# An audio tower with graph attention on one core: order of the lookups, unread products, sort steps per iteration, and where inverse roots are computed

## The chip, the cores and the metric

The kernel runs on one core of one Trainium2 chip. The metric is the device time of one execution in microseconds (us). TensorE has two clock levels, 1.2 and 2.4 GHz; the granted clock of a stretch is its share of full speed, so 0.50 is 1.2 GHz all along and 1.00 is 2.4 GHz. Engines are named as in the profile: PE is TensorE (PEld its weight loads), DVE is VectorE, ACT is ScalarE, POOL is GpSimd, SP is SyncE.

## What is computed

The reference, cut to what matters (16 sequences of 735 places after the convolution, 64 channels, 262144 edges between nodes):

```python
h = conv1d(x, cos(phases) * w_real - sin(phases) * w_imag)      # 16 taps
# a recurrent net on layernorm(h): 735 steps, two layers of 128
x = layernorm(h) @ in_W.T + in_b
for l in range(2):
    hs = scan(lambda s, b: tanh(s @ A[l].T + b), x @ B_W[l].T + B_b[l])
    x = layernorm(x + hs @ C_W[l].T + C_b[l] + x @ D_W[l].T + D_b[l])
h = h + x @ out_W.T + out_b
# graph attention over edges gates four experts, on z = layernorm(h)
e = leaky_relu(a_src[src] + a_dst[dst]);  alpha = softmax of e over the edges of each dst
g = top2_softmax(layernorm(segment_sum(hh[src] * alpha) + b_gat).mean(heads))
out = h + sum(g[ei] * (gelu(z @ W1[ei] + b1[ei]) @ W2[ei] + b2[ei]) for ei in range(4))
```

## The kernel before

**Three parts follow each other.** A pipeline of 56 iterations (i from -3 to 52) computes convolution, recurrent net and normalisations in chunks of 16 time steps. Beside it VectorE sorts the 262144 edge keys and finds, for each node, where its run of edges begins. Then a loop of 67 rounds gathers the source rows of the edges (GpSimd issues 1072 gathers, L674) and scans them, with the experts beside it. Last, the states at the run ends are gathered (L684) and merged.

**The pipeline.** An iteration has 16 slots j. In each slot TensorE makes one recurrent step of layer 0 and one of layer 1 (`step`, L1591, products of 16 columns), and ScalarE their tanh (L719), on which the next slot's steps wait. Behind the steps each slot has other products of 256 columns: mixes in slots 0 and 1 (L1623 to L1627), spreads of inverse roots over the partitions in slots 2, 7 and 8 (`spread`, L1658), variances in slots 3 to 5 (`variance`, L1639), inputs in slots 6 and 7 (L1604, L1606), convolution taps in slots 9 to 15 (L1672), attention rows in slot 12 (L1700), output in slot 13 (L1685). All engines work through lists written out by hand, in order.

**Inverse roots.** In slot 6 VectorE writes the seeds for four normalisations at once (`seeds`, L1235 and L1237). Twelve steps of Newton's method follow, each waiting for the one before. In iterations before `SORTED_IN`, which is 32, GpSimd makes them (L603 to L611, in a loop of its own over `NEWTON`). From iteration 32 on VectorE makes them in slot 7 (`roots`, L1242 to L1250). The last step waits for the spreads of slots 7 and 8, which read the old roots. TensorE needs the new roots in slot 2 of the next iteration. VectorE then applies roots in `normed`: slots 3 and 4 (L1275, L1265), slots 9 and 10 (L1275, L1278). ScalarE's centring of layer 1 in slot 9 (L756) waits for the `normed` of slot 9, and the tanh of slot 10 stands behind it.

**What VectorE does beside it.** `sort_and_search` is a generator; `advance` takes pieces of it between the pipeline's instructions. `QUOTA` says in which slots of an iteration a piece may stand (11 of 16; before iteration 0 in each slot), and `PHASES` where it pauses for TensorE. The pieces are: sort steps (two tensor_tensor of 1024 columns per comparison; after every such phase 4 groups of transposes); then for k from 0 to 7 the lookups (`below`, `onehot`, products of samples on TensorE, `line`, L955 to L978), which say in which line of 32 sorted keys a run may begin; k 0 to 3 are half one (the runs of destinations), 4 to 7 are half two. Then the lane keys, `post(0)` to `post(3)` on the lines loaded for half one, the places (`place`, L1052), lane numbers, and `post(4)` to `post(7)`.

**GpSimd after its roots** issues in this order: the lines of k 0 to 3 (`windows`, L639, 23 indirect DMAs each), waits for the places, 60 scatters of starts (L647), the lines of k 4 to 7 (L639), 32 more starts (L647), the first rows (L663), the loop's gathers (L674).

**Unread products.** `fill` (L1584) issues products whose result nobody reads. Ten stand in slot 2 of the iterations in `FULL_LOAD`; single ones stand in slots with a step and nothing else.

```python
QUOTA = [1, 1, 1, 0, 0, 1, 0, 0, 0, 1, 1, 1, 1, 1, 1, 1]
NEWTON = range(-2, NCH + 6)
FULL_LOAD = (0, 6, 16, 28, 40)
on_gpsimd = lambda i: i < SORTED_IN
```

Of the kernel before, what the change touches and what calls it, by code (L numbers as in the profile page):

```python
# [11 lines left out]
def audio_tower_program(nc, x_t, params, edges, out):  # L12
# [30 lines left out]
    STEPS = 16  # L43
    W = STEPS * B
    NCH = TP // STEPS
# [31 lines left out]
    with ctx:  # L77
# [210 lines left out]
        s_pol = sem("gpsimd_root_step")  # L288
# [31 lines left out]
        s_lbc = sem("lane_numbers_spread")  # L320
        s_st = sem("starts_scattered")
# [80 lines left out]
        FULL_LOAD = (0, 6, 16, 28, 40)  # L402
# [9 lines left out]
        QUOTA = [1, 1, 1, 0, 0, 1, 0, 0, 0, 1, 1, 1, 1, 1, 1, 1]  # L412
# [6 lines left out]
        for k in range(8):  # L419
            PHASES += [("v", 2)]  # L420
            for _ in GROUPS:
                PHASES += [("s", 1), ("v", 3)]
            PHASES += [("v", 2)]
        PHASES += [("v", 4 + 17), ("gap", 4), ("v", 10 + 2), ("s", 1), ("v", 9), ("gap", 2), ("v", 17), ("gap", 4), ("v", 1)]

        def plan():
# [29 lines left out]
        on_gpsimd = lambda i: i < SORTED_IN  # L456
# [6 lines left out]
        def _(sp):  # L463
# [39 lines left out]
            rows_out(28)  # L503
# [53 lines left out]
        def _(pool):  # L557
# [36 lines left out]


            roots_by = Steps(pool, s_pol)
            X0, X1, X2, X3 = [nw[:, k, :] for k in range(4)]
            for i in NEWTON:
                if not on_gpsimd(i):
                    continue  # L600
                pool.wait_ge(s_seed, 2 * (i + 3))
                for k, (a, b) in enumerate(ROOT_STEPS):
                    roots_by.link(pool.tensor_tensor(out=X2, in0=X1, in1=X1, op=ALU.mult))  # L603
                    roots_by.link(pool.tensor_tensor(out=X2, in0=X2, in1=X0, op=ALU.mult))  # L604
                    roots_by.link(pool.tensor_scalar(X2, X2, a, b, ALU.mult, ALU.add))  # L605
                    if k < 2:
                        roots_by.link(pool.tensor_tensor(out=X1, in0=X2, in1=X1, op=ALU.mult))  # L607
                for k in range(4):
                    if through(f"n{k}", i):
                        pool.wait_ge(s_rb[k], through(f"n{k}", i))  # L610
                pool.tensor_tensor(out=X3, in0=X2, in1=X1, op=ALU.mult).then_inc(s_new, 1)  # L611
# [211 lines left out]
        def _(dve):  # L823
# [10 lines left out]
            def sort_and_search():  # L834
# [184 lines left out]
                for k in range(4):  # L1019
                    yield from post(k)  # L1020
# [90 lines left out]
                for k in range(4, 8):  # L1111
                    yield from post(k)
# [723 lines left out]
```

## Time and profile before

| what | us |
|---|---|
| median of 3 runs (lowest, highest) | 3242.92 (3217.89, 3283.48) |
| the profiled execution | 3233.22 |
| its span in the profile | 3231.5 |
| seeds of iteration -2 / 5 / 32 / 45 start at | 75.12 / 242.46 / 855.73 / 1260.62 |
| first start scattered (places known) | 1359.86 |
| first gather of the loop | 1600.62 |

The span is what lies between the first and the last instruction; 1.7 us of the execution lie outside it. The third row cuts the pipeline where an iteration's seeds begin, so that a stretch from seeds to seeds is one iteration. In the rows below "x" counts instructions, "[a <-b]" is the idle time before an instruction and what ended it, and an fp32 product has two rows on PE.

### The profile page before, as it was taken

To read this page: it belongs to the slowest core of one execution; us is meant where nothing else is said; L and a number is where in the kernel's file an instruction comes from. 1 tells how busy PE (TensorE), PEld (TensorE's weight loads), DVE (VectorE), ACT (ScalarE), POOL (GpSimd) and SP (SyncE) were. 2 spreads that over 40 slices of the span, in tenths; PEclk is the share of its full clock that TensorE was granted. 3 is DMA by queue.
4 is the path that set the end of the run, shared out by engine and by line. 5 is a ranking of instruction groups with operands and counts; after the bars stand their busy time and mean duration, and the time that the engine had idled before them with its cause. 6 is when DMAs were issued, how large, how long until landed. Compare 5 with 4: busy or idle time off the path is not lost.

```text
span 3231.5 us, 31288 instructions
## 1 busy us (share of the span) xinstructions
PE 1925.7 (60%) x7954; PEld 1447.4 (45%) x7954; DVE 1484.0 (46%) x4192; ACT 825.2 (26%) x2506; POOL 1955.3 (61%) x1880
## 2 busy tenths in 40 slices
PE   2699999999999999700077667776777600000000
PEld 1477877778777777500054444544445400000000
DVE  8965667567643444601033333333333333333377
ACT  0133555445433333100023323233223300000000
POOL 2754565446334500177777777777777777777783
PEclk8667999889766765555555555555555555555555
DMA  4360000000000000000011111111111111111321
GB/s 123 129 252 1 2 2 2 2 2 2 29 6 7 9 1 1 6 4 13 11 32 29 31 32 31 29 32 31 32 30 29 31 22 19 18 19 18 126 76 24
DMA packets 123486, 104.36 MB, mean 32 GB/s; under 512 B 73824, under 2 KB 111999, under 8 KB 118143
## 3 DMA queue, kind: packets, MB, share of 16 engines
q1 hardware_dynamic: 70047, 72.80, 6.9%
q0 software_dynamic: 46288, 16.33, 6.0%
q10 hardware_dynamic: 7056, 14.02, 1.2%
q8 instruction: 52, 0.85, 0.1%
q14 instruction: 43, 0.35, 0.0%
HBM read 41.52 MB, written 61.57 MB: 32 GB/s over the span
## 4 chain that ended last, share of the span: by engine, by line
POOL 34%; PE 27%; DVE 15%; issue 12%; DMA 9%; ACT 1%; DVEq 0%; POOLq 0%; SPq 0%; ACTq 0%
POOL gathered L674 19%; DMA gathered<-node_rows,ix_st 9%; PE bank L1591 8%; PE bank L1672 5%; POOL ends L684 4%; POOL area L639 3%; PE bank L1658 3%; PE bank L1639 3%; POOL starts L647 2%; POOL ring L604 2%; PE bank L1623 2%; POOL ring L603 1%; POOL ring L605 1%; POOL ring L607 1%; DVE add L1345 1%
## 5 line engine op out<-in xcount | busy, mean ns | idle before, releaser
L674 POOL DMA_INDIRECT gathered<-node_rows,ix_st x1072 | 1085.8, 1013 | 341.5 <-issue 305.2
L1591 PEld LDWEIGHTS bank<-ring,params 128*128 128x128 f32 x2940 | 531.3, 233 | 168.6 <-ACT ring L719 91.8
L719 ACT ACTIVATE ring<-bank,cols 128x16 f32<-128x16 f32 x1472 | 371.4, 273 | 650.2 <-PE bank L1591 632.3
L1591 PE MATMUL bank<-ring,params 128*128 128x16 f32 x2940 | 494.1, 281 | 29.1 <-ACT ring L719 27.4
L1326 DVE TENSOR_TENSOR sc_e<-gathered,fil 128x32 f32<-128x32 f32 x134 | 29.4, 220 | 845.5 <-DMA gathered<-node_rows,ix_st 845.5
L1756 PE MATMUL bank<-XT,params 128*128 x368 | 217.4, 695 | 219.7 <-ACT area L794 219.7
L603 POOL TENSOR_TENSOR ring<-ring 128x256 f32<-128x256 f32 x102 | 105.3, 1033 | 353.4 <-DVE ring L1237 348.1
L1672 PE MATMUL bank<-XT,wr 128*128 128x256 f32 x736 | 304.2, 519 | 25.1 <-DVE ring L1235 20.5
L639 POOL DMA_INDIRECT area<-keys,line x184 | 198.5, 1079 | 189.0 <-DVE line L978 134.1
L1761 PE MATMUL bank<-params,area 128*128 128x64 f32 x736 | 253.2, 448 | 29.5 <-ACT area L794 29.5
L1770 PE MATMUL bank<-ident,lane_mg 128*128 128x128 f32 x8 | 2.1, 441 | 442.9 <-DVE lane_mg L1369 442.9
L647 POOL DMA_INDIRECT starts<-rows,place x92 | 90.9, 988 | 268.5 <-DVE place L1052 240.7
L1763 PE MATMUL bank<-params,ones 1*128 1x64 f32 x736 | 252.2, 444 | 0.0
L1756 PEld LDWEIGHTS bank<-XT,params 128*128 128x128 f32 x368 | 94.5, 318 | 319.2 <-ACT area L794 319.2
L1761 PEld LDWEIGHTS bank<-params,area 128*128 128x128 f32 x736 | 184.3, 310 | 100.3 <-issue 62.4
L1763 PEld LDWEIGHTS bank<-params,ones 1*128 1x128 f32 x736 | 183.1, 308 | 43.4
L1770 PEld LDWEIGHTS bank<-ident,lane_mg 128*128 128x128 f32 x8 | 1.8, 327 | 443.1 <-DVE lane_mg L1369 443.1
L776 ACT ACTIVATE pex<-arg 128x64 f32<-128x64 f32 x134 | 34.4, 256 | 605.1 <-DVE arg L1337 605.1
L1672 PEld LDWEIGHTS bank<-XT,wr 128*128 128x128 f32 x736 | 152.2, 246 | 33.5 <-issue 26.3
L1658 PE MATMUL bank<-ring,select 128*128 128x256 f32 x368 | 143.2, 499 | 40.2 <-POOL ring L611 40.2
L1700 PE MATMUL bank<-wg,XT 64*128 64x24 f32 x184 | 37.9, 328 | 194.4 <-DVE XT L1278 194.4
L684 POOL DMA_INDIRECT ends<-states,place x92 | 123.5, 1342 | 35.2 <-issue 27.7
(377 smaller groups left out, 3348.2 us busy)
## 6 DMA issues: line engine op xcount, KB each, us to landing
states<-lane_src SPq DMA_DIRECT2D x24, 1024.0 KB, 25.5
gathered<-node_rows,ix_st POOLq DMA_INDIRECT x1072, 2.4
states<-dump SPq DMA_DIRECT2D x136, 96.0 KB, 2.0
experts_out<-area ACTq DMA_DIRECT2D x47, 256.0 KB
XT<-experts_out SPq DMA_DIRECT2D x3, 2944.0 KB, 10.5
starts<-lane_src SPq DMA_DIRECT2D x4, 1024.0 KB, 7.1
area<-keys,line POOLq DMA_INDIRECT x184, 2.4
area<-experts_out SPq DMA_DIRECT2D x1, 2944.0 KB, 24.2
```

The source lines that it names most:

```text
L603: roots_by.link(pool.tensor_tensor(out=X2, in0=X1, in1=X1, op=ALU.mult))
L639: pool.indirect_dma_start(win[:, k % 4, n, :], None, keys_lines, bass.IndirectOffsetOnAxis(ap=line[:, k, n:n + 1], axis=0), bounds_check=l ...
L647: pool.indirect_dma_start(starts_d, bass.IndirectOffsetOnAxis(ap=place[:, 0, b:b + 1], axis=0), rows[:, b, HEADS + F:ROW], None, bounds_ch ...
L674: pool.indirect_dma_start(G[:, k, u, :], None, table, bass.IndirectOffsetOnAxis(ap=ix_st[:, k, u:u + 1], axis=0), bounds_check=last_node, ...
L684: pool.indirect_dma_start(ends[:, b, :], None, states_d, bass.IndirectOffsetOnAxis(ap=place[:, 1, b:b + 1], axis=0), bounds_check=last_pla ...
L719: act.activation(hs[l][:, c % 3, j * B:(j + 1) * B], bank[STEP_BANK[l][c % 2]][:, j * B:(j + 1) * B], ACT.Tanh, bias=cols[:, B_B + l:B_B + ...
L1591: mm(bank[STEP_BANK[l][c % 2]][:, j * B:(j + 1) * B], aw[:, l, :], before_, start=False, stop=True, skip_group_check=True)\
L1658: mm(to, select[:, k, :], nw[:, 3, :], start=True, stop=True).then_inc(s_rb[k], 1)
L1672: last = mm(bank[2][:, 0:W], wr[:, tap, :], XT[:, c * W + 2 * tap * B:c * W + 2 * tap * B + W], start=(tap == 0), stop=(tap == TAPS // 2 - 1))
L1756: mm(bank[e][:, 0:W], w1s[:, e, :], XT[:, ds(c * W, W)], start=True, stop=True).then_inc(s_hidp, 1)
L1761: mm(bank[4 + q][:, e * C:(e + 1) * C], hid[:, e, q * P:(q + 1) * P], w2s[:, e, :], start=True, stop=False)
L1763: last = mm(bank[4 + q][:, e * C:(e + 1) * C], ones[0:1, :], b2row[:, e * C:(e + 1) * C], start=False, stop=True)
```

## The change

- Roots: the loop of GpSimd goes, and VectorE makes the roots in slot 7 of all iterations.
- `QUOTA` lets a piece stand in 12 slots of 16: slots 4 and 8 are new, slot 14 goes. The stretch with a piece in every slot lasts to the end of iteration 4 (8 iterations where there were 3). `SORTED_IN`, the iteration in which the sort ends, becomes 27.
- Order: lookups 0 to 3, lane keys, lookups 4 and 5, a pause of 32 slots, `post` 0 to 3, places, lane numbers, lookups 6 and 7, a pause to the end of the pipeline, `post` 4 to 7. The lookups get three empty pieces each, which leave slots free.
- Unread products: five (in place of ten in five iterations) in slot 2 of 37 iterations: 0 to 9, the odd ones from 11 to 27, and 28 to 45.
- A semaphore (`lane_numbers_compared`) lets TensorE's lookups 6 and 7 wait until the lane numbers have been read out of the bank they share. SyncE sends the rows of 26 chunks, where it was 28, before it shifts the run starts.

```diff
-        FULL_LOAD = (0, 6, 16, 28, 40)
-        QUOTA = [1, 1, 1, 0, 0, 1, 0, 0, 0, 1, 1, 1, 1, 1, 1, 1]
+        QUOTA = [1, 1, 1, 0, 1, 1, 0, 0, 1, 1, 1, 1, 1, 1, 0, 1]
-        for k in range(8):
-            PHASES += [("v", 2)]
-            for _ in GROUPS:
-                PHASES += [("s", 1), ("v", 3)]
-            PHASES += [("v", 2)]
-        PHASES += [("v", 4 + 17), ("gap", 4), ("v", 10 + 2), ("s", 1), ("v", 9), ("gap", 2), ("v", 17), ("gap", 4), ("v", 1)]
+        def pick(ks):
+            phases = []
+            for k in ks:
+                phases += [("v", 5), ("gap", 1)]
+                for _ in GROUPS:
+                    phases += [("s", 1), ("v", 3)]
+                phases += [("v", 2)]
+            return phases
+        PHASES += pick(range(4)) + [("v", 4)] + pick((4, 5)) + [("gap", 32), ("v", 17), ("gap", 4), ("v", 10 + 2), ("s", 1), ("v", 9)]
+        PHASES += pick((6, 7)) + [("gap", 128), ("v", 17), ("gap", 4), ("v", 1)]
-                        room = QUOTA[at % STEPS] if at >= 3 * STEPS else 1
+                        room = QUOTA[at % STEPS] if at >= 8 * STEPS else 1
-        on_gpsimd = lambda i: i < SORTED_IN
-            rows_out(28)
+            rows_out(26)
-            for i in NEWTON:
-                if not on_gpsimd(i):
-                    continue
-                pool.wait_ge(s_seed, 2 * (i + 3))
...
-                pool.tensor_tensor(out=X3, in0=X2, in1=X1, op=ALU.mult).then_inc(s_new, 1)
-                    if j == 7 and i in NEWTON and not on_gpsimd(i):
+                    if j == 7 and i in NEWTON:
                         roots(i)
+                for k in (4, 5):
+                    yield from pick(k)
                 for k in range(4):
                     yield from post(k)
...
+                for k in (6, 7):
+                    yield from pick(k)
                 for k in range(4, 8):
                     yield from post(k)
-                    if i in FULL_LOAD and j == 2:
-                        fill(10, i, j)
+                    if j == 2 and 0 <= i < NCH and (i < 10 or i > SORTED_IN or i % 2):
+                        fill(5, i, j)
```

**Place one: VectorE in iteration 16.** L1235 and L1237 are the seeds; L1275 and L1278 apply roots in slots 9 and 10 (`normed`); L913 and L916 are sort steps. Before:

```order
L1265 TENSOR_TENSOR ring<-XT,bank 64x256
L916 TENSOR_TENSOR keys_a<-keys_b 128x32x32
L1235 TENSOR_SCALAR ring<-bank 128x256
L1237 TENSOR_SCALAR ring<-ring 128x256
L1275 TENSOR_TENSOR ring<-ring,bank 128x256
L913 TENSOR_TENSOR keys_b<-keys_a 128x64x16
L1278 TENSOR_TENSOR XT<-XT,bank 64x256
L916 TENSOR_TENSOR keys_b<-keys_a 128x64x16
```

The same place in the change, from the last four of the twelve root steps (L1239 to L1247) that now stand between the seeds and slot 9; the `normed` are L1272 and L1275 here, the sort steps L899 and L902:

```order
L1239 TENSOR_TENSOR ring<-ring 128x256
L1240 TENSOR_TENSOR ring<-ring 128x256
L1241 TENSOR_SCALAR ring<-ring 128x256
L1247 TENSOR_TENSOR ring<-ring 128x256
L899 TENSOR_TENSOR keys_b<-keys_a 128x64x16
L1272 TENSOR_TENSOR ring<-ring,bank 128x256
L902 TENSOR_TENSOR keys_b<-keys_a 128x64x16
L1275 TENSOR_TENSOR XT<-XT,bank 64x256
```

Twelve root steps and one sort step (slot 8) have come between the seeds and the `normed` of slot 9.

**Place two: TensorE in slots 1 and 2 of iteration 17.** L1591 (L1595 in the change) are the recurrent steps, L1623 and L1627 (L1627 and L1631) mixes, L1658 (L1662) spreads. Before:

```order
L1591 MATMUL bank<-ring,params 128x16 x2
L1623 MATMUL bank<-ring,params 128x256
L1627 MATMUL bank<-ring,params 128x256
L1591 MATMUL bank<-ring,params 128x16 x2
L1658 MATMUL bank<-ring,select 128x256 x2
L1591 MATMUL bank<-ring,params 128x16 x2
```

And in the change:

```order
L1627 MATMUL bank<-ring,params 128x256
L1631 MATMUL bank<-ring,params 128x256
L1588 MATMUL bank<-zeros,mean 128x256 x5
L1595 MATMUL bank<-ring,params 128x16 x2
L1662 MATMUL bank<-ring,select 128x256 x2
```

Five unread products stand ahead of the recurrent steps of slot 2.

**Place three: VectorE where lookup 3 ends.** L978 (L967 in the change) writes the line numbers. Before, lookup 4 (L955, L957) follows, and the places (L1052) come behind the seeds of iteration 49:

```order
L978 TENSOR_TENSOR line<-counted,line_f 128x23
L1292 SCALAR_TENSOR_TENSOR XT<-bank,cols,XT 128x256
L955 TENSOR_SCALAR area<-area,row 128x2944
L957 SCALAR_TENSOR_TENSOR area<-area,row 128x2944
L965 TENSOR_TENSOR area<-bank,node_id 128x384
```

In the change the lane keys (L980) follow, and the places (there L1046) come behind the seeds of iteration 44:

```order
L967 TENSOR_TENSOR line<-counted,line_f 128x23
L980 TENSOR_SCALAR lane_src<-keys_a 128x2048
L1232 TENSOR_SCALAR ring<-bank 128x256
L1234 TENSOR_SCALAR ring<-ring 128x256
L1239 TENSOR_TENSOR ring<-ring 128x256
```

The places have moved up by five iterations.

## Rows read from the trace of the kernel before

**Rows 1.** The page, granted clock in 40 equal slices of the span

```profile
PEclk8667999889766765555555555555555555555555
```

**Rows 2.** Stretches of the program: us, busy time of each engine, granted clock, DMA, GB/s

```profile
75.12:242.46 167.34, 135.61 (x475) 104.41 (x475) 134.53 (x111) 42.46 (x151) 115.53 (x84) 0.63 0.45 184
242.46:855.73 613.27, 593.36 (x3352) 477.71 (x3351) 401.31 (x432) 304.36 (x1134) 325.44 (x325) 0.91 0.02 5
855.73:1260.62 404.89, 383.27 (x1816) 302.85 (x1816) 173.85 (x367) 138.52 (x516) 106.03 (x92) 0.67 0.03 5
1359.86:1599.27 239.41, 13.50 (x36) 7.53 (x34) 29.27 (x82) 3.07 (x10) 183.36 (x184) 0.51 0.06 9
1600.62:3037.00 1436.38, 697.09 (x1936) 475.39 (x1936) 492.25 (x2688) 305.96 (x593) 1087.45 (x1074) 0.50 0.17 27
```

**Rows 3.** Timeline of POOL, from the places to the loop: start us, us

```profile
1359.86 1.02 POOL L647 DMA_INDIRECT starts<-rows,place  x1 [240.74 <-DVE place L1052]
...
1437.34 1.05 POOL L639 DMA_INDIRECT area<-keys,line  x1 [0.30 <-issue]
...
1599.27 1.05 POOL L663 DMA_INDIRECT first_rows<-node_rows,first_u  x1 [0.30 <-issue]
```

**Rows 4.** Single iterations, seeds to seeds, as in rows 2

```profile
75.12:99.66 24.54, 8.53 (x22) 5.15 (x22) 24.20 (x21) 2.21 (x4) 17.71 (x12) 0.64 0.00 0
635.87:656.59 20.72, 20.06 (x124) 16.36 (x123) 17.69 (x19) 10.82 (x43) 13.43 (x12) 1.00 0.01 2
584.86:614.67 29.81, 29.81 (x133) 24.27 (x133) 10.04 (x14) 12.41 (x44) 8.35 (x12) 0.68 0.01 1
986.66:1021.08 34.42, 32.28 (x139) 24.91 (x138) 15.00 (x29) 10.84 (x40) 22.38 (x19) 0.60 0.06 9
1051.21:1077.77 26.56, 24.14 (x147) 19.52 (x147) 11.41 (x29) 10.00 (x38) 18.04 (x18) 0.81 0.08 12
```

**Rows 5.** PE alone around falls of the clock, iterations 33, 39 and 44

```profile
890.26:897.70 7.44, 5.53 (x36) 1.00 0.00 0
897.70:918.20 20.50, 20.50 (x83) 0.50 0.01 2
1077.77:1085.50 7.73, 6.32 (x48) 1.00 0.01 2
1085.50:1095.70 10.20, 10.20 (x35) 0.50 0.07 9
1232.89:1242.50 9.61, 7.70 (x58) 1.00 0.01 3
1242.50:1290.00 47.50, 47.50 (x192) 0.50 0.00 0
```

**Rows 6.** Waits of PE between 860 and 1290 us, longest first

```profile
PE bank L1591 <- ACT ring L719: 18.5, 10, 2.4
```

**Rows 7.** Timeline of iteration 39, from seeds to the step that waits

```profile
1077.77 0.42 DVE L1235 TENSOR_SCALAR ring<-bank 128x256 f32<-128x256 f32 x1 [1.80 <-issue]
...
1083.21 0.43 DVE L1250 TENSOR_TENSOR ring<-ring 128x256 f32<-128x256 f32 x1
...
1083.55 0.41 DVE L1275 TENSOR_TENSOR ring<-ring,bank 128x256 f32<-128x256 f32 x1
...
1084.00 0.47 ACT L756 ACTIVATE ring<-bank,cols 128x256 f32<-128x256 f32 x1 [1.82 <-DVE ring L1275]
...
1084.69 0.62 PE L1591 MATMUL bank<-ring,params 128*128 128x16 f32 x4 [1.41 <-ACT ring L719]
```

**Rows 8.** Timeline of PE: a stop in iteration 20, roots on GpSimd

```profile
577.01 2.07 PE L1658 MATMUL bank<-ring,select 128*128 128x256 f32 x4 [3.65 <-POOL ring L611]
```

**Rows 9.** Steps of roots on POOL and of the sort on DVE, ns min/median/max

```profile
L604 POOL TENSOR_TENSOR ring<-ring x102: 722/1585/1745, 77.5 to 844.1; 128x256 f32<-128x256 f32 x102
...
L900 DVE TENSOR_TENSOR keys_b<-keys_a x11: 1219/1233/1665, 384.9 to 788.3; 128x1024 f32<-128x1024 f32 x11
```

**Rows 10.** Timeline of PE: ten unread products in iteration 40

```profile
1099.14 4.48 PE L1584 MATMUL bank<-zeros,mean 128*128 128x256 f32 x20
```

More of the change, by code:

```diff
@@ L287, in audio_tower_program @@
         s_seed = sem("root_seeds_ready")
-        s_pol = sem("gpsimd_root_step")
         s_new = sem("roots_ready")
@@ L320, in audio_tower_program @@
         s_lbc = sem("lane_numbers_spread")
+        s_lread = sem("lane_numbers_compared")
         s_st = sem("starts_scattered")
@@ L593, in _ @@
                       allow_small_or_imprecise_dtypes=True).then_inc(s_query, 1)
-            roots_by = Steps(pool, s_pol)
-            X0, X1, X2, X3 = [nw[:, k, :] for k in range(4)]
-            for i in NEWTON:
-                if not on_gpsimd(i):
-                    continue
-                pool.wait_ge(s_seed, 2 * (i + 3))
[L602 to L610, printed above, removed]
-                pool.tensor_tensor(out=X3, in0=X2, in1=X1, op=ALU.mult).then_inc(s_new, 1)
             none = pool.alloc_register("none")
@@ L950, in sort_and_search, with pick @@
                 dve.wait_ge(s_query, 1)
-                for k in range(8):
+                def pick(k):
                     r, pc = k // 4, k % 4
@@ L956, in sort_and_search @@
                     yield
+                    yield
                     dve.scalar_tensor_tensor(out=onehot[:, :], in0=queries[:, :], scalar=row8[:, 0, k:k + 1],
                                              in1=below[:, :], op0=ALU.is_gt, op1=ALU.mult).then_inc(s_oh, 1)
+                    yield
+                    yield
                     yield
@@ L980, in sort_and_search @@
                     yield
+                for k in range(4):
+                    yield from pick(k)
                 keys_l = KEYS[1 - SORTED]
@@ L1098, in sort_and_search @@
                                              op0=ALU.is_equal, op1=ALU.mult))
-                did(dve.scalar_tensor_tensor(out=later[:, :], in0=first_row_b, scalar=dfl[:, 0:1], in1=before[:, :],
-                                             op0=ALU.is_equal, op1=ALU.mult))
+                dve.scalar_tensor_tensor(out=later[:, :], in0=first_row_b, scalar=dfl[:, 0:1], in1=before[:, :],
+                                         op0=ALU.is_equal, op1=ALU.mult).then_inc(s_lread, 1)
                 me.last()
+                dve.wait_ge(s_lread, 1)
                 did(dve.tensor_scalar(eq_last[:, :], eq_last[:, :], -1.0, -NONE, ALU.add, ALU.mult))
@@ L1109, in sort_and_search @@
                 yield
+                for k in (6, 7):
+                    yield from pick(k)
                 for k in range(4, 8):
@@ L1552, in turns_and_picks, with pick @@
                 pe.wait_ge(s_te, 14 * 4)
-                for k in range(8):
+                def pick(k):
                     pe.wait_ge(s_oh, k + 1)
@@ L1563, in turns_and_picks @@
                         yield
-                pe.wait_ge(s_sd, 8 * len(GROUPS))
+                for k in range(6):
+                    yield from pick(k)
+                pe.wait_ge(s_sd, 6 * len(GROUPS))
                 pe.wait_ge(s_lidx, 1)
@@ L1569, in turns_and_picks @@
                 yield
+                pe.wait_ge(s_lread, 1)
+                for k in (6, 7):
+                    yield from pick(k)
             side = turns_and_picks()
```

## The prediction

> **What bounds the kernel now.** I read the page first for the clock, then the stretches of the program, then the chain from the places to the loop, and last single iterations. The loop of gathers and the merge behind it (from 1600.62 us to the end) are not touched [rows 2], so the question is when the loop may start. Its start is set by GpSimd: it has idled 240.74 us when the places come at 1359.86, then issues 60 starts, 92 line loads and 32 starts without a pause, and reaches the first rows at 1599.27 [rows 3]. So 239.4 us of issue hang on the places, and the places are a piece of the pipeline: they come some 99 us after the seeds of iteration 45, at 1260.62 [rows 2, 3]. What counts is how long the iterations are, and in which one the places stand.
>
> The iterations come in two kinds [rows 2]. In 242.46 to 855.73 (iterations 5 to 31, roots on GpSimd) one lasts 613.27/27 = 22.7 us at a granted clock of 0.91. In 855.73 to 1260.62 (32 to 44, roots on VectorE) one lasts 404.89/13 = 31.1 us at 0.67; the page shows the same in its slices 11 to 15 [rows 1]. VectorE is busy for 0.43 of that time, so its amount of work isn't what costs. Single iterations say what does: 20.72 us at full clock, 29.81 at 0.68, 34.42 at 0.60 [rows 4]. It is the clock.
>
> And the clock falls because of where VectorE makes the roots. In iteration 39 the seeds start at 1077.77, the last root step at 1083.21, `normed` of slot 9 at 1083.55; ScalarE's L756 has waited 1.82 us for it, the tanh stands behind L756, and TensorE stops for 1.41 us [rows 7]. Up to 1085.50, 7.7 us after the seeds, the clock is 1.00, and then it is 0.50 for 10.2 us. Iterations 33 and 44 are the first and the last of ten that come to their seeds at full clock, and in all ten it falls within 10 us of the seeds (7.4, 7.7 and 9.6 in the three shown) [rows 5]. TensorE's waits for the tanh in this stretch are just ten, 18.5 us in all, mean 1.85, longest 2.4 [rows 6]. The other three iterations come to their seeds at half clock and have no stop, since TensorE's slots then last longer than VectorE's chain. With roots on GpSimd there is no such wait in the middle of an iteration: GpSimd works until slot 2 of the next. That is late at times (TensorE stops for 3.65 us at 577.01 [rows 8], and the next iteration takes 29.81 [rows 4]), but the mean stays 22.7.
>
> **Roots on VectorE in all iterations.** Iterations 5 to 31 get the form of 32 to 44, and I take the pace of the latter for them, corrected:
> - 31.1 us is the start.
> - The lookups' products on TensorE go and the sort's transposes come. I set them against each other.
> - The stop grows: slot 8 now holds a sort step between the roots and `normed` of slot 9, 1.23 us with GpSimd idle [rows 9]. So it is 1.85 + 1.2 = 3.1 us in place of 1.85, and is surely no milder for the clock.
> - The unread products, below: +0.5 on the mean of these iterations.
> - The iterations of the end of the first kind had lookups whose long VectorE pieces stood side by side; spacing these takes some away, say 0.8.
>
> That is 31.1 + 1.2 + 0.5 - 0.8 = 32.0 us for an iteration, and I use it for 5 to 44. The bounds of this term: if the clock never fell, an iteration would be 20.7 [rows 4] + 3.1 + 1.5 for unread products = 25.3. If it came to half clock and stayed, it would be near 36: in 34.42 at 0.60 some 6.9 us are at full clock, 2 of them a stop, the other 27.5 carry the remaining three quarters or so of the work [rows 4], and 27.5/0.77 is 36.
>
> Iterations 5 to 31: 27 x 32.0 = 864 for 613, **+251 us**. Iterations 32 to 44: 13 x 32.0 = 416 for 405, **+11**.
>
> **More sort steps at the start.** Iterations -2 to 4 took 167.34 us [rows 2] and now hold 16 pieces each. The first of them was VectorE's alone: busy 24.20 of 24.54 us for 16 sort steps and seeds [rows 4], or 1.47 a sort step with GpSimd beside it. With GpSimd idle a step takes 1.22 to 1.23 [rows 9]: 16 x 1.23 = 19.7, seeds and roots 5.8 [rows 7], two `normed` 0.8: 26.3 us. Five of these and two (3 and 4, with both layers at work) at 31 make 193, **+26**. The gain beside it is the contention that goes: GpSimd's L604 takes 0.72 us alone and 1.59 at the median [rows 9]. The Trainium skill says why (SBUF — State Buffer, section "Who interferes with whom"): a VectorE instruction with two SBUF inputs and a GpSimd instruction that reads SBUF exclude each other. The trace agrees, 0.72 against 1.59 us. If the steps stayed at 1.47 us, five iterations would take 30 us each, and the sum would be 19 us higher.
>
> **Unread products.** Ten take 4.48 us at full clock [rows 10], so five take 2.2, and 4.4 at half. There are 37 times five where there were five times ten. They stand in slot 2, after the dense slots 0 and 1, where the clock mostly comes back anyway, and far from the stop in slots 9 to 11. The ten of iteration 40 did not keep its clock up: it fell as in the others. Their full price would be 2.2 to 4.4 an iteration that has them; they give back perhaps half where they bring the clock back sooner. I count +1.5 at full clock, and +0.5 over what is in the 31.1 on the mean of 5 to 31, where two thirds have them. Bounds: -3 (they save the iterations that never come back) to +3.5.
>
> **Order.** Places stand behind the seeds of iteration 44, where they stood behind those of 49. This is the real gain: they were 99.2 us after the seeds of 45 [rows 2, 3] and are now about 8 before them, **-107**. Behind them GpSimd's list is the same: 239.4 us [rows 3]. The lines of lookups 6 and 7 are known in iterations 47 and 49, and GpSimd asks for them 77 + 60 = 137 us after the places, in iteration 50 or so: no wait. The rows for its last 32 starts need the pipeline's end, in iteration 52, some 150 us after the places; it asks after 197. The line loads that held VectorE inside the pipeline now stand behind it, which nothing on GpSimd's chain waits for. Semaphore and `rows_out`: nothing.
>
> **Sum.** +26 + 251 + 11 - 107 = +181 (I use 180). The profiled execution took 3233 us (span 3231.5 and 1.7 around it), 10 below the median of 3243, which spreads by 65. 3233 + 180 = 3413 us.
>
> **Rivals.**
> - *The clock holds.* For it: only 1.41 us of waiting were needed for a fall, and unread products are the remedy for an idle TensorE. Against it: ten falls in ten, and the products aren't in the slots that fall. Then the seeds of 45 are at 75 + 5 x 26.3 + 2 x 27 + 40 x 25.3 = 1272, the places at 1264, 96 earlier: 3137 us, faster. This is the case on the other side; it decides below (1368 - 268)/40 = 27.5 us an iteration. The Trainium skill (TensorE: Matmul & The Clock Gate, "Why this matters for your kernels") warns of idle gaps between bursts of matmuls that are longer than those seen here; by that rule stops of 1.4 to 3.1 us would leave the clock alone, and this rival would win. The trace differs: the clock fell behind a stop of 1.41 us.
> - *It holds in part*: products in slot 2 bring the clock back a slot or two sooner, and some stops pass. At 28.5 us an iteration the seeds of 45 are at 268 + 1140 = 1408, the places at 1400, +40: 3273 us, no difference.
> - *It stays at half clock in most iterations*, as iteration 36 nearly was (34.42 us at 0.60 [rows 4]): 36 x 40 = 1440, places at 1700, +340: 3573 us.
> - *The change only moves slack*: if GpSimd's list, not the places, set the loop, nothing would move. Its 240.74 us of idling [rows 3] exclude it.
>
> **How the numbers follow.** Forecast 3413: 0.72. Clock holds, 3137: 0.07. Holds in part, 3273: 0.11. Mostly half clock, 3573: 0.10. The forecast's own spread is 1.5 us an iteration over 40, some 60 us either way, and 20 for the rest; towards the neighbours I go to 3300 and 3530. A measurement of this kernel can tell about 2% from no change. Slower by over 2% (above 3308): 0.82; within: 0.11; faster: 0.07.
>
> **What would show it.** In the profile after: seeds of iterations 5 to 44 some 32 us apart; a granted clock near 0.65 from slice 3 to slice 19; a TensorE wait for the tanh of about 3 us in each iteration, and the fall just behind it; the first start at about 1540 us and the first gather at 1780; from there to the end the same 1631 us; no POOL rows before the line loads; early iterations of 26 us on a busy VectorE. I am wrong if the clock is 1.00 over several iterations on end with roots on VectorE, or if GpSimd waits for lines or rows behind the places.

## The result and the profile after

The change made the kernel slower by 4.6%: 3381.33 us, median of 4 runs (3370.27 to 3386.01), a ratio of 1.0462 (95% interval 1.0381 to 1.0544) to the kernel before. Forecast were 3413 us, with a range from 3300 to 3530. Ratios leave out runs over 1.5% above the fastest of their kernel (fast runs are compared with fast ones), here two of the kernel before, whose median over all four is 3260.97.

The profiled execution took 3381.92 us (span 3380.2), 148.7 more than the one before. The page of the changed kernel, POOL's busy tenths and the granted clock in 40 slices of 84.5 us:

```profile
POOL 1000000000003540017777777777777777777783
PEclk8667777777776776775555555555555555555555
```

The clock had a stretch of 9s and 8s before, in slices 5 to 10 [rows 1]. Now it has none: from slice 2 on no slice is above 7. POOL is empty from there until its line loads in slice 13. The stretches of the changed kernel, cut at the seeds of iterations -2, 5, 32 and 45 as in [rows 2] (us, busy time of PE, PEld, DVE, ACT, POOL, granted clock, DMA, GB/s), and last the loop with all behind it:

```profile
75.12:256.02 180.90, 139.73 (x517) 108.77 (x517) 172.46 (x222) 42.44 (x152) 0.00 (x0) 0.68 0.41 170
256.02:1098.90 842.88, 781.58 (x3564) 620.46 (x3563) 479.35 (x769) 310.69 (x1134) 29.73 (x25) 0.74 0.02 4
1098.90:1515.42 416.52, 388.75 (x1781) 307.74 (x1780) 154.63 (x351) 137.20 (x516) 92.13 (x81) 0.72 0.03 4
1750.00:3380.20 1630.20, 697.70 (x1938) 475.92 (x1938) 629.60 (x2949) 309.84 (x602) 1210.39 (x1165) 0.50 0.17 34
```

Iterations 5 to 31 take 842.88/27 = 31.2 us each, where they took 22.7. VectorE is busy for 479 of 843 us, so again it isn't its amount of work. Iterations 32 to 44 take 32.0. The timeline of POOL, from the places to the first gather (with one instruction of VectorE, L944, that is needed below), answers to [rows 3]:

```profile
1500.97 1.02 POOL L633 DMA_INDIRECT starts<-rows,place  x1 [235.24 <-DVE place L1046]
...
1578.90 3.27 DVE L944 SCALAR_TENSOR_TENSOR area<-area,row 128x2944 bf16<-128x2944 f32 x1
...
1579.27 3.76 POOL L633 DMA_INDIRECT starts<-rows,place  x1 [0.30 <-issue]
...
1748.56 1.05 POOL L649 DMA_INDIRECT first_rows<-node_rows,first_u  x1 [0.30 <-issue]
1749.91 1.01 POOL L660 DMA_INDIRECT gathered<-node_rows,ix_st  x1 [0.30 <-issue]
```

It has the same form as before: GpSimd idles for the places, then issues without a pause. The first start comes 14.4 us before the seeds of 45 (1515.42), where it came 99.2 us behind them. From it to the first rows GpSimd needs 247.6 us, where it needed 239.4: four of the scatters took 2.1 to 3.8 us (the slowest is the L633 that starts at 1579.27) and not 0.98. All four run beside the wide instructions of lookups 6 and 7 on VectorE: two beside L941 (1.75 us each, from 1531.85 and 1574.52), two beside L944 (3.28 and 3.27 us, from 1533.64 and 1578.90). Each ends only 0.1 to 0.9 us behind that instruction. The change has put these two lookups behind the places; before, the scatters had no lookup beside them.

So the 148.7 us are made of: iterations -2 to 4, 180.90 - 167.34 = +13.6; iterations 5 to 31, +229.6; iterations 32 to 44, +11.6; place of the places, -14.4 - 99.2 = -113.7 (from unrounded times); GpSimd's list, +8.2; from the first gather on, -0.6.

One iteration shows how the 229.6 come about. The timeline of iteration 12 of the changed kernel, start, us, then the instruction, answers to [rows 7]:

```profile
480.08 0.42 DVE L1232 TENSOR_SCALAR ring<-bank 128x256 f32<-128x256 f32 x1
...
485.52 0.43 DVE L1247 TENSOR_TENSOR ring<-ring 128x256 f32<-128x256 f32 x1
485.87 1.22 DVE L902 TENSOR_TENSOR keys_a<-keys_b 128x1024 f32<-128x1024 f32 x1
487.00 0.41 DVE L1272 TENSOR_TENSOR ring<-ring,bank 128x256 f32<-128x256 f32 x1
...
487.45 0.47 ACT L742 ACTIVATE ring<-bank,cols 128x256 f32<-128x256 f32 x1 [3.96 <-DVE ring L1272]
...
488.14 0.66 PE L1595 MATMUL bank<-ring,params 128*128 128x16 f32 x4 [3.56 <-ACT ring L705]
```

Seeds at 480.08, last root step at 485.52, then the sort step of slot 8 (L902, 1.22 us), and only then `normed` (L1272). ScalarE's centring has waited 3.96 us for it. The tanh stands behind the centring, and TensorE stops for 3.56 us. PE alone, ahead of the fall and behind it (us, busy, clock, DMA, GB/s):

```profile
480.08:488.60 8.52, 4.96 (x32) 1.00 0.01 2
488.60:505.70 17.10, 17.10 (x54) 0.50 0.01 1
```

The clock is 1.00 up to 0.5 us after the stop and 0.50 for the next 17.1 us, in which PE doesn't idle at all. That is the picture of [rows 5]. In iterations 5 to 44 the granted clock falls in 34 of 40, each time between 1.9 us ahead of the end of a stop and 2.6 us behind it. Iterations 5, 17 and 18 keep it at 1.00 and take 25.1, 21.5 and 24.1 us; 10, 16 and 20 begin at half clock and have no stop of 0.5 us. TensorE's waits for the tanh between 256 and 1500 us (in all, times, longest) number 35 (34 of 1.8 us or more, and one of 0.5), with a mean of 2.46 us:

```profile
PE bank L1595 <- ACT ring L705: 86.2, 35, 3.8
```

### The profile page after: what moved, and what is told of

Read it like the earlier page. It is cut to its first block, busy times and chain, and to the rows that moved or that the text cites. A ratio compares the mean times of both kernels' runs of the same rounds, so it can differ in the third digit from the quotient of the medians.

```text
span 3380.2 us, 31816 instructions
## 1 busy us (share of the span) xinstructions
PE 2120.8 (63%) x8224; PEld 1597.3 (47%) x8224; DVE 1578.8 (47%) x4600; ACT 830.3 (25%) x2506; POOL 1527.5 (45%) x1472
## 4 chain that ended last, share of the span: by engine, by line
PE 29%; POOL 27%; DVE 21%; issue 12%; DMA 9%; ACT 2%; DVEq 1%; POOLq 0%; SPq 0%
POOL gathered L660 18%; DMA gathered<-node_rows,ix_st 9%; PE bank L1595 8%; PE bank L1676 7%; POOL ends L670 4%; POOL starts L633 3%; PE bank L1588 3%; POOL area L625 3%; PE bank L1627 2%; DVE keys_a L868 2%; DVE ring L1240 2%; DVE ring L1239 2%; DVE keys_b L868 2%; PE bank L1643 2%; PE bank L1662 1%
## 5 line engine op out<-in xcount | busy, mean ns | idle before, releaser
L1595 PEld LDWEIGHTS bank<-ring,params 128*128 128x128 f32 x2940 | 562.0, 247 | 249.3 <-ACT ring L705 167.3
L1595 PE MATMUL bank<-ring,params 128*128 128x16 f32 x2940 | 526.1, 293 | 97.8 <-ACT ring L705 97.3
L1676 PE MATMUL bank<-XT,wr 128*128 128x256 f32 x736 | 358.3, 601 | 25.5 <-DVE ring L1232 20.9
L633 POOL DMA_INDIRECT starts<-rows,place x92 | 98.2, 1068 | 263.0 <-DVE place L1046 235.2
L1272 DVE TENSOR_TENSOR ring<-ring,bank 128x256 f32<-128x256 f32 x92 | 38.4, 418 | 373.8 <-PE bank L1662 373.6
L1676 PEld LDWEIGHTS bank<-XT,wr 128*128 128x128 f32 x736 | 178.8, 287 | 37.0 <-issue 26.9
L1588 PE MATMUL bank<-zeros,mean 128*128 128x256 f32 x420 | 138.9, 484 | 2.7 <-ACT ring L711 2.7
## 6 DMA issues: line engine op xcount, KB each, us to landing
area<-experts_out SPq DMA_DIRECT2D x1, 2944.0 KB, 23.8
```

Source lines behind the costliest of these rows:

```text
L633: pool.indirect_dma_start(starts_d, bass.IndirectOffsetOnAxis(ap=place[:, 0, b:b + 1], axis=0), rows[:, b, HEADS + F:ROW], None, bounds_ch ...
L1588: mm(bank[2][:, 0:W], mean128[:, :], zeros[:, :], start=True, stop=True)
L1595: mm(bank[STEP_BANK[l][c % 2]][:, j * B:(j + 1) * B], aw[:, l, :], before_, start=False, stop=True, skip_group_check=True)\
L1676: last = mm(bank[2][:, 0:W], wr[:, tap, :], XT[:, c * W + 2 * tap * B:c * W + 2 * tap * B + W], start=(tap == 0), stop=(tap == TAPS // 2 - 1))
```

## The experiments

The theory: late work of VectorE between seeds and `normed` makes ScalarE's centring late, which makes the tanh late, and the short stop of TensorE costs the clock. Rivals: the cost is in another part of the change (order, unread products, slot 8), or in what the root steps take from VectorE.

**Roots back on GpSimd, all else as changed.** The loop of GpSimd from before is put back for the iterations before 27:

```diff
+        on_gpsimd = lambda i: i < SORTED_IN
-                    if j == 7 and i in NEWTON:
+                    if j == 7 and i in NEWTON and not on_gpsimd(i):
```

> The changed kernel with the roots back on GpSimd in iterations before 27. Theory (VectorE's roots stop TensorE in slot 10, and the clock falls behind each stop): iterations 5 to 26 go from about 31 us to 23 to 24, 28 to 44 stay near 32, the places come some 165 us earlier (about 1335 us) and the time is about 3215 us. Rival (the fives of unread products and the denser sort steps are what costs): the roots matter little, the time stays above 3330 us.

Measured: 3262.58 us (3248.98 to 3294.02), 1.0052 (1.0019 to 1.0085) of the kernel before. The stretches, iterations 5 to 26 and 27 to 44, of this kernel:

```profile
257.98:808.07 550.09, 531.56 (x2851) 428.37 (x2850) 346.39 (x365) 253.66 (x934) 282.80 (x264) 0.87 0.01 2
808.07:1394.53 586.46, 547.87 (x2493) 432.46 (x2492) 219.72 (x491) 189.86 (x716) 121.78 (x105) 0.71 0.03 8
```

and of the changed kernel:

```profile
256.02:938.41 682.39, 632.24 (x2851) 502.36 (x2850) 414.13 (x628) 257.63 (x934) 0.00 (x0) 0.74 0.01 2
938.41:1515.42 577.01, 538.09 (x2493) 425.84 (x2492) 219.86 (x492) 190.26 (x716) 121.86 (x105) 0.72 0.04 8
```

With the same PE instructions (x2851), iterations 5 to 26 take 25.0 us instead of 31.0. So 119 of the 3381 us are the roots of the sort stage; the rest of the change comes out even. The time was expected 48 us lower: iterations 5 to 26 were to take 23 to 24 us and took 25.0, which is 22 to 44 of them. Six stops of TensorE for GpSimd's roots (13.7 us in all, longest 3.7) stand in them, and five of their seven falls of the clock are at such a stop. Beside the kernel before, the sum is this. The places are 114 us earlier within the pipeline than in the kernel before (14.5 us ahead of the seeds of 45 and not 99.2 behind them). Three stretches take that back: iterations 5 to 26 are 45 us longer than before (550.1 against 505.0), those from 27 to 31 58 us longer (166.6 against 108.3) because the sort ends in 27 and GpSimd stops making roots there, and 32 to 44 15 us longer. The early iterations and GpSimd's list add some 22.

**GpSimd makes roots until iteration 34.** As above with `i < 35`, to see whether that last reading holds.

> As e1_gpsimd_roots, but GpSimd makes the roots up to iteration 34 and not only to 26. Theory: iterations 27 to 34, which took 33 us with roots on VectorE, take 24 to 27; the places come about 55 us earlier, the time is about 3205 us. Rival (the lookups, not the roots, make iterations from 28 on slow): within 20 us of 3262.

Measured: 3200.31 us (3184.17 to 3220.18), 0.9863 (0.9777 to 0.9948), as expected. Iterations 27 to 31, whose lookups and places stand as in the run above, in this run:

```profile
822.63:931.70 109.07, 108.01 (x715) 88.49 (x714) 44.32 (x82) 51.91 (x200) 47.80 (x60) 1.00 0.04 12
```

109.1 us at full clock, 21.8 an iteration, where the same iterations with roots on VectorE took 166.6. In the lookups, too, it is the place of the roots, at 11.5 us an iteration. Iterations 5 to 26 are the same in both kernels and took 567.6 us here and 550.1 there: 17 us in such a stretch can differ from one execution to the next.

**The roots alone, in the kernel before.** The other way round:

```diff
-        on_gpsimd = lambda i: i < SORTED_IN
+        on_gpsimd = lambda i: False
```

> The kernel before with one edit: roots on VectorE in all iterations. Theory: iterations 5 to 31 go from 22.7 to about 31 us at a granted clock near 0.7, the places come about 220 us later, the time is about 3460 us. Rival (roots cost only their own stop of 1.4 to 1.9 us an iteration): 27 x 1.9 = 50 us, about 3295 us.

Measured: 3418.22 us (3362.49 to 3421.11). Its four runs spread by 59 us, so no ratio is given: three took 3417 to 3421, the profiled one (3419.28) among them, and one took 3362.49, which is still 114 us above the 3248.91 that the kernel before took beside it. Iterations 5 to 31, and TensorE's waits for the tanh over the same stretch:

```profile
236.64:1010.24 773.60, 741.30 (x3353) 587.68 (x3352) 488.71 (x756) 311.28 (x1134) 1.19 (x1) 0.74 0.01 3
```

```profile
PE bank L1591 <- ACT ring L719: 30.5, 19, 2.6
```

The iterations go from 22.7 to 28.7 us. I had expected about 40 us more in all, 100 more than the shortest run. 19 stops, 30.5 us in all and 1.6 at the mean, without the sort step of slot 8, go with 773.6 - 613.3 = 160 us, at a clock of 0.74 where it was 0.91. Some of the 160 belongs to this execution: iterations 32 to 44, whose instructions are those of the kernel before, took 436.0 us in it and not 404.9. That roots alone cost over 100 us stands in all four runs; the 160 stands in one profile of a long one. And one stop passed without a fall. Iteration 11 of this profile, and its one wait:

```profile
414.65:437.20 22.55, 20.74 (x133) 16.66 (x132) 14.60 (x25) 12.05 (x44) 0.00 (x0) 1.00 0.01 2
PE bank L1591 <- ACT ring L719: 1.8, 1, 1.8
```

**The stop without the roots.** Is it the stop, or what root steps take from GpSimd, ScalarE or memory? In the kernel before, GpSimd keeps the roots and VectorE gets 15 steps in slot 7 that change nothing and wait for each other:

```diff
+                    if j == 7 and on_gpsimd(i) and i in NEWTON:
+                        spare_work()
```

> The kernel before, roots on GpSimd up to iteration 31 as there, but in those iterations VectorE makes 15 steps in slot 7 that change nothing (each multiplies a spare stretch by 1, some 0.3 us and in a chain, 5 us in all). Theory (what counts is that VectorE comes late to its normed of slot 9, whatever keeps it): stops of TensorE and falls of the clock as with roots on VectorE, iterations 5 to 31 at 28 to 32 us, time 3390 to 3480 us. Rival (it is the roots' own path, new roots that come late, that costs): iterations near 23 to 24 us, time under 3310 us.

Measured: 3574.96 us (3552.09 to 3590.19), 1.1017 (1.0937 to 1.1097). That is about 100 us more than expected: the iterations took 34.0 us and not 28 to 32, and a spare step took 0.66 us at the median and not some 0.3. The spare steps, iterations 5 to 31, and the waits in them:

```profile
L1256 DVE TENSOR_SCALAR ends<-ends x510: 277/656/780, 76.9 to 1164.7; 128x240 f32<-128x240 f32 x170
...
265.19:1184.44 919.25, 790.22 (x3353) 625.94 (x3353) 598.61 (x837) 312.34 (x1134) 200.78 (x325) 0.69 0.01 3
```

```profile
PE bank L1599 <- ACT ring L719: 114.1, 24, 6.8
PE bank L1557 <- ACT keys_b L710: 9.8, 2, 4.9
PE bank L1557 <- ACT keys_a L710: 4.9, 1, 4.9
```

34.0 us an iteration, with the roots where they were, stops of 4.8 us at the mean and no wait for GpSimd's roots in the list. A late VectorE is enough; its being late with roots isn't needed.

**The centring moved out of the way.** If ScalarE's centring of layer 1 stands in slot 11 and not 9, the tanh of slots 10 and 11 stand ahead of it and don't wait for `normed`. All else is the changed kernel, roots on VectorE throughout:

```diff
-                    if j in (8, 9):
-                        l = j - 8
+                    if j in (8, 11):
+                        l = (j - 8) // 3
```

> The changed kernel, but ScalarE centres layer 1 in slot 11 and not 9, so that the tanh of slots 10 and 11 no longer stand behind VectorE's normed of slot 9; all work is the same. Theory: the stops go and with them most falls of the clock; iterations 5 to 44 take 24 to 26 us at a clock over 0.9, the places come at about 1260 us, the time is about 3140 us. Rival (the clock falls because VectorE's roots lengthen the iteration anyway, wherever TensorE waits): the wait moves to another slot, iterations stay near 31 us and the time within 40 us of 3380.

Measured: 3214.58 us (3197.04 to 3232.97), 0.9889 (0.9821 to 0.9957): between the two expectations. Its longest waits from 256 to 1340 us tell why:

```profile
PE bank L1704 <- DVE XT L1275: 47.9, 22, 3.4
...
PE bank L1595 <- ACT ring L705: 2.5, 2, 1.5
```

The wait for the tanh is gone (2.5 us), and the next one has taken its place: the attention rows of slot 12 wait for the second `normed`. The iterations took 27.6 us at the mean and not 24 to 26, so the stop that moved kept the time some 75 us above what was expected. From iteration 29 to 37 the kernel alternates: one iteration at 22.0 to 22.4 us and clock 1.00, the next at 32.7 and 0.74. The waits alternate with it: the even ones have a stop of 3.4 us for the second `normed`, the odd ones have none of 0.5 us. Why only each second one has it isn't taken apart.

**That wait moved as well.** In addition the attention rows go from slot 12 to 14, their copy from 13 to 15, and no sort step stands in slots 8 and 9:

```diff
-        QUOTA = [1, 1, 1, 0, 1, 1, 0, 0, 1, 1, 1, 1, 1, 1, 0, 1]
+        QUOTA = [1, 1, 1, 0, 1, 1, 0, 0, 0, 0, 1, 1, 1, 2, 1, 1]
-                    if j == 13:
+                    if j == 15:
...
-                if j == 12:
+                if j == 14:
                     done += attention_rows(i)
```

> The changed kernel with both waits for VectorE moved out of the way: ScalarE centres layer 1 in slot 11, the attention rows go from slot 12 to 14 (their copy from 13 to 15), and no sort or lookup piece stands in slots 8 and 9 (two in slot 13). Roots on VectorE as in the change. Theory (stops of TensorE drop the clock, VectorE's roots as such don't): falls mostly gone, iterations 5 to 44 at 23 to 25 us and a clock over 0.9, places at about 1240 us, time about 3110 us. Rival (a kernel whose VectorE makes the roots can't keep the clock): falls as in the change, time above 3220 us.

Measured: 3075.42 us (3074.35 to 3085.74), 0.9463 (0.9398 to 0.9529), 35 us below what was expected. Iterations 5 to 26, then 27 to 42 and into 43, and the waits from 255 to 1240 us:

```profile
255.12:846.98 591.86, 566.10 (x2842) 448.41 (x2841) 421.56 (x639) 253.17 (x930) 1.17 (x1) 0.82 0.02 5
...
846.98:1197.00 350.02, 349.10 (x2273) 282.99 (x2273) 198.63 (x434) 165.93 (x644) 109.23 (x92) 1.00 0.04 7
```

```profile
PE bank L1627 <- ACT rows L753: 19.5, 12, 2.1
```

Here is the proof from the other side. With all roots on VectorE and no stop in the lookups, 350 us pass at a clock of 1.00 with iterations of 21.2 to 22.6 us, against 32.0. In the sort stage twelve falls stay. Ten of them stand at the mix of slot 0 (L1627), which now waits up to 2.1 us for the late copy of slot 15; two at waits for the tanh of 0.9 and 1.2 us. Iterations 43 and 44, behind the 350 us, are the other exception: the clock falls in both, with no longer stop than this:

```profile
1194.98:1240.01 45.03, 44.16 (x233) 35.09 (x232) 27.02 (x75) 19.32 (x76) 27.83 (x24) 0.89 0.05 5
PE bank L1595 <- ACT ring L705: 0.4, 1, 0.4
```

So a stop isn't the only thing that can cost the clock; what did it there stays open.

**The copy one slot earlier.** Attention rows in slot 13, their copy in 14, two pieces in slot 15:

```diff
-        QUOTA = [1, 1, 1, 0, 1, 1, 0, 0, 1, 1, 1, 1, 1, 1, 0, 1]
+        QUOTA = [1, 1, 1, 0, 1, 1, 0, 0, 0, 0, 1, 1, 1, 1, 1, 2]
```

> e5_no_stop with its one wait that is left taken away: there the copy of the attention rows in slot 15 stands behind a square that waits for VectorE, and TensorE stops 2.1 us for it in slot 0, 13 times, with a fall behind each. Here attention rows are in slot 13, their copy in slot 14, and the second piece is in slot 15. Theory: the 11 or so falls of iterations 7 to 25 go, iterations 5 to 26 take 22 to 23.5 us where they took 26.9, the time is about 3000 us. Rival (the falls of the sort are due to its amount of VectorE work, 12 sort steps and the roots): falls stay, the time is 3050 to 3090 us.

Measured: 3066.45 us (3065.13 to 3072.09), 0.9449 (0.9382 to 0.9516), the fastest of all and 9 us below the run before it. Theory had said about 3000; the time lies in the range of the rival, 3050 to 3090. Iterations 5 to 26, and the waits from 256 to 1207 us:

```profile
256.46:802.04 545.58, 526.60 (x2851) 421.11 (x2850) 421.26 (x638) 252.85 (x934) 1.17 (x1) 0.89 0.02 6
```

```profile
PE bank L1595 <- ACT ring L705: 18.0, 13, 3.1
PE bank L1546 <- DVE keys_a L873: 1.6, 1, 1.6
...
PE bank L1546 <- DVE keys_b L873: 1.1, 1, 1.1
```

The wait of L1627 is gone, and the iterations took 24.8 us, down from 26.9. Eight falls remain in the sort stage, seven at waits for the tanh of 0.9 to 3.1 us and one at the wait of 1.1 us of a transpose (L1546); the transpose's wait of 1.6 us, in iteration 13, had no fall. What makes the tanh late there I haven't taken apart; that no stop is left in the sort stage was the false assumption. The rival, that it is the amount of VectorE's work in the sort which keeps the falls, isn't excluded: that work may be what makes the tanh late. And of the 46 us that iterations 5 to 26 gained, 20 reach the end in these two profiles: iterations 27 to 44 took 405.0 us for 393.0, with a new fall in 36, and the places come 18.8 us ahead of the seeds of 45 (first start at 1188.17), where they came 34.8 ahead (1205.18).

**A free slot 8.** In the changed kernel the sort step of slot 8 goes to slot 14, nothing else:

```diff
-        QUOTA = [1, 1, 1, 0, 1, 1, 0, 0, 1, 1, 1, 1, 1, 1, 0, 1]
+        QUOTA = [1, 1, 1, 0, 1, 1, 0, 0, 0, 1, 1, 1, 1, 1, 1, 1]
```

> The changed kernel with the piece of slot 8 moved to slot 14, so that no sort step stands between the roots and the normed of slot 9. My term of the prediction: the stops go from about 3 to 1.9 us in the sort and the clock falls all the same; 1.2 us an iteration in 20 iterations, 3345 to 3365 us. Rival (a stop of 1.9 us beside sort steps passes without a fall in many iterations): under 3310 us.

Measured: 3345.44 us (3320.58 to 3349.10), 1.0307 (1.0234 to 1.038), 36 us faster than the change and at the low end of what was expected. Iterations 5 to 26 in its profile (one of its shortest runs, 3320.81), and the waits from 256 to 1458 us:

```profile
256.49:887.40 630.91, 598.80 (x2852) 475.98 (x2851) 420.48 (x633) 256.05 (x934) 0.00 (x0) 0.78 0.01 2
```

```profile
PE bank L1595 <- ACT ring L705: 65.4, 36, 3.4
```

28.7 us an iteration, for 31.0. There are about as many stops, shorter ones: 33 of 0.9 to 3.4 us, and three of 0.4 to 0.5. The clock falls at each of the 33, and at none of the three. Shortening the stops gained 36 us; taking them away, in the runs above, 306.

**The unread products, in three settings.** First they go from the changed kernel:

```diff
-                    if j == 2 and 0 <= i < NCH and (i < 10 or i > SORTED_IN or i % 2):
-                        fill(5, i, j)
```

> The changed kernel without its fives of unread products (single ones stay). My term of the prediction, that they cost a little more than they give back: iterations 1 to 1.5 us shorter where they stood, the time 3320 to 3370 us. Rival (they bring the clock back and are needed when roots are on VectorE): iterations of 34 to 36 us, the time above 3430 us.

Measured: 3365.11 us (3348.72 to 3424.31), 1.0359 (1.0291 to 1.0427), as expected, and some 16 us less than with them. The intervals of the two ratios overlap, so that it is faster isn't shown; that it isn't 50 us slower, as the rival had it, is. Its iterations 5 to 31 and 32 to 44:

```profile
253.09:1083.08 829.99, 772.67 (x3382) 610.13 (x3381) 479.09 (x770) 312.63 (x1134) 31.08 (x27) 0.69 0.02 5
1083.08:1480.61 397.53, 374.76 (x1650) 295.28 (x1649) 154.36 (x350) 138.69 (x516) 90.43 (x79) 0.66 0.03 5
```

The clock is lower than with them (0.69 and 0.66 for 0.74 and 0.72), the time lower as well: 12.9 us over 18 fives and 19.0 over 13, 0.7 and 1.5 us a five. This profile is of the shortest of the four runs, 16 us below their median, so these two are upper bounds more than sizes. The fives buy clock here, and it doesn't pay for them.

Second, they stand in the kernel before, in place of its tens:

```diff
-                    if i in FULL_LOAD and j == 2:
-                        fill(10, i, j)
+                    if j == 2 and 0 <= i < NCH and (i < 10 or i > SORTED_IN or i % 2):
+                        fill(5, i, j)
```

> The kernel before with one edit: five unread products in slot 2 of the iterations that the change names, in place of ten in five iterations (with the sort's end at 32: iterations 0 to 9, odd ones to 31, and 33 to 45). My term (they cost 2.2 us at full clock and give back part of it): 20 to 50 us slower than before. Rival (they keep the clock up and pay): faster than before.

Measured: 3218.78 us (3210.84 to 3222.02), 0.9897 (0.9828 to 0.9967). I had expected it 20 to 50 us slower, and it is 1% faster. The first row is iterations 5 to 30, the second 32 to 44:

```profile
247.07:802.50 555.43, 546.61 (x3328) 444.36 (x3328) 387.20 (x414) 292.48 (x1094) 311.17 (x312) 1.00 0.01 2
...
825.60:1254.09 428.49, 401.56 (x1928) 318.92 (x1928) 173.42 (x368) 137.09 (x516) 107.29 (x92) 0.70 0.03 7
```

With the roots on GpSimd the clock is 1.00 for 555 us on end, with not one fall (a stop of 1.5 us for GpSimd's roots in iteration 16 passes), and iterations 5 to 31 take 21.4 us instead of 22.7. Where VectorE makes the roots they hold nothing up: 33.0 us for 31.1.

Third, they go from the fastest kernel.

> e9_last_wait without the fives of unread products. If they keep the clock up (as in e8_fives_alone, where it was 1.00 through the whole sort): falls come back, iterations of 25 us and more, the time 60 us or more above e9_last_wait. If, with the stops gone, they only cost: the time is 20 to 80 us below it.

Measured: 3082.58 us (3080.69 to 3092.05), 0.9492 (0.9425 to 0.9558), 16 us slower than with them. Neither expectation holds: it was to be 60 us or more above, or 20 to 80 below. First iteration 30 and then iterations 16 to 18, with fives:

```profile
867.32:889.41 22.09, 21.77 (x156) 17.68 (x156) 10.77 (x27) 10.30 (x40) 16.89 (x17) 1.00 0.09 15
524.03:596.58 72.55, 69.64 (x379) 55.49 (x379) 61.33 (x91) 33.57 (x124) 0.00 (x0) 0.88 0.01 2
```

and without them:

```profile
895.98:915.99 20.01, 19.61 (x146) 15.80 (x146) 10.85 (x28) 10.30 (x40) 15.13 (x17) 1.00 0.09 14
530.85:634.45 103.60, 100.69 (x359) 79.17 (x358) 61.42 (x90) 34.85 (x124) 0.00 (x0) 0.56 0.01 1
```

At full clock a five costs 22.09 - 20.01 = 2.1 us. Once the clock has fallen, without fives it stays low over iterations 16 to 18: 103.6 us at 0.56, against 72.6 at 0.88. These three show the difference at its largest; over iterations 5 to 26 the clock was 0.80 without the fives and 0.89 with them, the time 567.6 us and 545.6.

## Why the prediction came out as it did

**What bounds the kernel: held.** The loop with all behind it takes the same time, and its start hangs on the places; GpSimd waits for nothing behind them.

**The roots and the clock: the mechanism held, and it is shown.** Taking the roots off VectorE gives 119 us back; a late VectorE with no roots costs as much and more; moving the waits away with the roots in place brings the clock to 1.00 for 350 us. What isn't shown is that a stop must cost the clock: single ones of up to 1.8 us passed (iteration 11 of the roots alone), and in iterations 43 and 44 of the run with two waits moved it fell with none longer than 0.4 us. In iterations 17 and 18 of the change the clock was 1.00 twice on end with roots on VectorE, short of the "several" that would have refuted the prediction. One rule of the Trainium skill stood against it (TensorE: Matmul & The Clock Gate, "Why this matters for your kernels"), which warns of idle gaps between bursts of matmuls longer than most of those here. By it most of the 33 stops in the run with a free slot 8, 1.9 us at the mean, would pass. The trace doesn't agree: the clock fell at each of them, and in the changed kernel at each from 1.8 us on.

**The pace of 32.0 us: right for 32 to 44 in part by luck, too high for 5 to 31.** Iterations 32 to 44 took 32.0, but not for the reason in the sum: no sort step stands in their slot 8, and their stops, 27.8 us in 13, are 2.1 us at the mean and not 3.1. What grew is their number, 13 where there were 10. In 5 to 31 the pace was 31.2, so the term is +230 and not +251. Three iterations (5, 17 and 18) kept the clock at 1.00, a small piece of the rival "it holds in part". The stop of 3.1 us was 3.56 in iteration 12 and 2.1 to 3.8 over the sort, since the sort step of slot 8 stands where I had put it; in the lookups it is mostly 1.8 to 2.2.

**The early iterations: mis-sized.** I had 193 us, they took 180.9. Those from -2 to 2 took 25.3 to 25.6 and not 26.3; the larger miss is in 3 and 4, at 27.4 and 26.5, where I had put the pace of the later ones (31), which holds a stop. These two have none: TensorE is busy for 53.7 of their 53.9 us, at clocks of 0.63 and 0.68.

**Unread products: the size fits this kernel, the reason was wrong.** I had counted +1.5 us for each at full clock, and with them out the lookups of one profile give 1.5 back. But I held that standing in slot 2, far from the stops, they do little for the clock. With GpSimd's roots they go with 555 us at 1.00 and pay; in the fastest kernel they are worth 16 us. That they fail here because a stop of 2 to 3.5 us comes in nearly each iteration in any case is my reading of these three pairs; their value would then be set by whether the next stop comes, and I had priced them as if it were their own.

**Order: right but for 7 us.** The places moved by -113.7 against -107: they stand 14.4 us ahead of the seeds of 45, not 8. **GpSimd's list: wrong to call it the same.** It took 8.2 us more, 7.2 of them in four slow scatters: 2.07, 2.23, 3.02 and 3.76 us for 0.98. I had looked only for waits of the list, and put nothing for lookups 6 and 7, which now run beside it; the four slow scatters are those beside their L941 and L944. A run that moves the two lookups away wasn't made.

The misses of -12, -21, 0, -7 and +8 give 32 us less than forecast: 3413 - 32 is the 3381 of the profile.

**The rival on the other side.** Its break-even of 27.5 us an iteration can be read off: with the centring in slot 11 the mean over 5 to 44 is (1358.44 - 256.10)/40 = 27.6, and that profile took 3222 us for 3233. The fastest kernel has (1206.99 - 256.46)/40 = 23.8. The clock could have held; it takes three waits moved along with the roots, and even then eight falls stay in the sort.

## What to carry to other kernels

Before moving a chain of work to an engine that is idle much of the time, write down what is queued behind it there, who waits for that, and when TensorE asks for it: the slack of an engine that is busy for 43% says nothing about the one place where it is on the path. A stop of TensorE of 2 or 3 us is to be priced at the stretch at half clock behind it, here some 10 us an iteration; making the stops a quarter shorter gave a ninth of what its absence gave, and when one wait is gone the next is to be looked for (tanh, attention rows, mixes) until none is left. Unread products paid where the clock was otherwise kept, and didn't where each iteration had a stop.

## What the runs showed of the hardware that I had not expected

- Five unread products in slot 2 of most iterations, 2.1 us each at full clock, go with a clock of 1.00 for 555 us with GpSimd making the roots; with three times ten over iterations 5 to 31 it was 0.91 [rows 2].
- Clock and stops can alternate: with the centring in slot 11, iterations without a stop, of 22.0 us at 1.00, and with one of 3.4 us, of 32.7 us at 0.74, came by turns from 29 to 37.
- Stops and falls don't match one to one. In iterations 5 to 44 the clock fell at each of the 34 stops of the changed kernel from 1.8 us on and at each of the 33 from 0.9 us on with slot 8 free; but 1.8 us passed once with the roots alone, 1.6 us once in the fastest kernel, and two falls came with no longer stop than 0.4 us.
- Of GpSimd's indirect DMAs to scatter the starts, 88 of 92 took 0.98 to 1.14 us; the four others, 2.07 to 3.76 us, are those beside VectorE's instructions on 128x2944 (L941, 1.75 us, and L944, 3.27 us), with no wait recorded ahead of them.
- VectorE's sort steps took 1.22 us beside an idle GpSimd and 1.47 beside a working one [rows 4, 9]; iteration -2, with 16 of them, took 25.3 us with twelve root steps added and 24.5 without. The Trainium skill (SBUF — State Buffer, "Who interferes with whom") names the pair that exclude each other; the trace agrees, with 0.72 us for GpSimd's root step alone and 1.59 beside VectorE [rows 9].
